# A graph layer with routed experts: x loaded first, edge index work between the tiles, bias added in SBUF

## The diff under test

The loads of x go first on SyncE's queue; the edge index loads move to ScalarE's queue, and fills on GpSimd move to VectorE and get smaller. The first 10 tiles of x are normalised as a group, the other 15 as a second; the index work, the weights of the edge encoder and the sources' columns are done between the tiles of the projection. The last table stores are of 3 and 2 tiles. The attributes are stored in two halves, the second during the pass. The first and second part of a tile's split go to ScalarE. The bias is broadcast into SBUF once and added to the reloaded x by three accumulating transfers on GpSimd's queue, behind the last gather; `x_bias` is gone.

```diff
+STORES = ((0, 5), (5, 5), (10, 5), (15, 5), (20, 3), (23, 2))
+FIRST = 10
+XPARTS = ((0, 8), (8, 8), (16, 9))
+SEL_AT = 15
...
         def _(sp):
-            sp.wait_ge(s_pad, 5)
...
             for g in range(XG):
...
-            sp.dma_start(x_bias[:, :], gnn_bias.partition_broadcast(NODES)).then_inc(s_bias, 16)
+            sp.dma_start(bias_b[:, :], gnn_bias.partition_broadcast(P)).then_inc(s_bias, 16)
...
+            for w0, n in STORES:
+                sp.wait_ge(s_hf, w0 + n)
+                sp.dma_start(node_tab[w0 * P:(w0 + n) * P, :].rearrange("(w p) c -> p w c", p=P),
+                             hf_all[:, w0:w0 + n, :]).then_inc(s_tab, 16)
...
+            store_attributes(0)
+            sp.wait_ge(s_logs[0], 16 * (2 + NPROD))
             for q in range(NQ):
+                if q == 2:
+                    store_attributes(1)
+                if q == KC // 4:
+                    sp.wait_ge(s_logs[1], 16 * NPROD)
...
             sp.wait_ge(s_hd, NK)
-            sp.wait_ge(s_biased, 16)
-            sp.dma_start(xs[:, 0:NW - 1, :], x_bias[0:(NW - 1) * P, :].rearrange("(w p) c -> p w c", p=P)).then_inc(s_xb, 16)
+            for i, (w0, n) in enumerate(XPARTS):
+                whole_n = min(w0 + n, NW - 1) - w0
+                sp.dma_start(xs[:, w0:w0 + whole_n, :], x[w0 * P:(w0 + whole_n) * P, :].rearrange("(w p) c -> p w c", p=P)).then_inc(s_x[i], 16)
...
         def _(pool):
-            pool.wait_ge(s_bias, 16)
-            pool.dma_start(x_bias[:, :], x[:, :], accum_op=ALU.add, max_dma_last_dim=8192).then_inc(s_biased, 16)
...
+            pool.wait_ge(s_bias, 16)
+            for i, (w0, n) in enumerate(XPARTS):
+                pool.wait_ge(s_x[i], 48 if i == len(XPARTS) - 1 else 32)
+                pool.dma_start(xs[:, w0:w0 + n, :], bias_b[:, :].unsqueeze(1).broadcast_to([P, n, C]), accum_op=ALU.add).then_inc(s_xb[i], 16)
...
         def _(act):
+            def keep_attributes(kb):
+                act.wait_ge(s_selps, 5 + kb)
+                for c in range(EF):
+                    act.activation(ea_r[kb][:, c, :], bank[ATTR_BANKS[kb][c]][0:KC, 0:EB], ACT.Copy)
+                for c in range(EF):
+                    a = act.activation(ea_bf[kb][:, c, :], bank[ATTR_BANKS[kb][c]][0:KC, 0:EB], ACT.Copy)
+                a.then_inc(s_attr_sb, 1)
+            def split_hi(w):
+                hi = h_parts[:, w, 0, :].rearrange("p (h d) -> p h d", h=H)
+                act.activation(hi, hf_all[:, w, H:HALL].rearrange("p (h d) -> p h d", h=H)[:, :, 0:D], ACT.Copy).then_inc(s_hi, 1)
+            def split_mid(w):
+                act.wait_ge(s_rest, w + 1)
+                act.activation(h_parts[:, w, 1, :], hr[:, w % 2, :], ACT.Copy).then_inc(s_mid, 1)
...
         def _(pe):
             for w in range(NW):
                 if w + 1 < NW:
                     turn_window(w + 1)
                 project(w)
+                if w == SEL_AT:
+                    place_blocks()
+            place_dst()
...
+            place_attributes(0)
...
+            place_attributes(1)
...
         def _(dve):
+            for w in range(FIRST):
+                window_stats(w)
+            spread_of_x(0, FIRST)
+            scale_of_x(0, FIRST, 1)
             for w in range(NW):
                 normalise(w)
+                if FIRST + 2 * w < NW:
+                    window_stats(FIRST + 2 * w)
+                if FIRST + 2 * w + 1 < NW:
+                    window_stats(FIRST + 2 * w + 1)
+                if w == 7:
+                    spread_of_x(FIRST, NW)
+                if w == 9:
+                    scale_of_x(FIRST, NW, 2)
+                if w == 10:
+                    block_ends()
+                if w in (11, 12):
+                    block_steps(w - 11)
+                if w in (13, 14):
+                    block_floats(w - 13)
+                if w == 14:
+                    dve.sem_inc(s_sel, 1)
+                if w == 17:
+                    step_windows()
+                if w == 18:
+                    step_sources()
...
+            step_targets()
+            keys()
+            split_attributes(0)
+            split_attributes(1)
...
-            def split(w):
...
+            def split_rest(w):
+                dve.wait_ge(s_hi, w + 1)
+                dve.tensor_tensor(hr[:, w % 2, :]..., rows, hi, ALU.subtract).then_inc(s_rest, 1)
+            def split_lo(w):
+                dve.wait_ge(s_mid, w + 1)
+                dve.tensor_tensor(h_parts[:, w, 2, :], hr[:, w % 2, :], h_parts[:, w, 1, :], ALU.subtract).then_inc(s_lo, 1)
```

More of the change, by code:

```diff
@@ L199, in bass_gnn_moe @@
         renc, at = part_of(work, at, [P, 2, 2, EB])
-        key_T, _ = part_of(work, 0, [P, SL])
+        key_T, _ = part_of(work, 0, [P, 2, 512])
         row_ring, at = part_of(work, 0, [P, RU, ROW])
@@ L294, in bass_gnn_moe @@
         s_hf = sem("s_hf")
-        s_split = sem("s_split")
+        s_hi = sem("s_hi")
+        s_rest = sem("s_rest")
+        s_mid = sem("s_mid")
+        s_lo = sem("s_lo")
         s_tab = sem("s_tab")
@@ L598, in _ @@
                 act.dma_start(we[:, :, EF], edge_b.rearrange("(a p) -> p a", p=P)).then_inc(s_wt, 16)
+            act.wait_ge(s_pad, 4)
+            full = (NB - 1) * EB
+            for t, v in ((dst_i, dst), (src_i, src)):
+                act.dma_start(t[:, 0, :], v[0:BC * EB].rearrange("(p e) -> p e", p=BC)).then_inc(s_edges, 16)
+                act.dma_start(t[0:BC - 2, 1, :], v[BC * EB:full - EB].rearrange("(p e) -> p e", p=BC - 2)).then_inc(s_edges, 16)
+                act.dma_start(t[BC - 2:BC - 1, 1, :], v[full - EB:full].rearrange("(a e) -> a e", a=1)).then_inc(s_edges, 16)
+                act.dma_start(t[BC - 1:BC, 1, 0:EDGES - full], v[full:EDGES].rearrange("(a e) -> a e", a=1)).then_inc(s_edges, 16)
+            whole = dst[0:full].rearrange("(t e) -> t e", e=EB)
+            with nc.allow_non_contiguous_dma("one word per block"):
+                act.dma_start(prev_i[1:BC - 1, 0:1], whole[0:BC - 2, EB - 1:EB]).then_inc(s_edges, 16)
+                act.dma_start(prev_i[BC - 1:BC, 0:1], whole[BC - 2:BC - 1, EB - 1:EB]).then_inc(s_edges, 16)
+                act.dma_start(prev_i[0:BC - 2, 1:2], whole[BC - 1:NB - 3, EB - 1:EB]).then_inc(s_edges, 16)
+                act.dma_start(prev_i[BC - 2:BC, 1:2], whole[NB - 3:NB - 1, EB - 1:EB]).then_inc(s_edges, 16)
             act.wait_ge(s_wps, 1)
@@ L720, in _ @@
                     relu(T)
+                if T + 3 == 20:
+                    act.wait_ge(s_logs[1], 16 * NPROD)
+                if T + 3 < NW:
+                    split_hi(T + 3)
+                if T + 2 < NW:
+                    split_mid(T + 2)
                 if 0 <= T - BACK < NK:
@@ L853, in _ @@
             t.then_inc(s_wps, 1)
[L854 to L872, removed]
-                for a in range(2):
-                    t = mm(bank[1][0:KC, kb * EB:(kb + 1) * EB], sel[:, a, kb * KC:(kb + 1) * KC], dst_f[:, a, :], start=a == 0, stop=a == 1)
-            t.then_inc(s_selps, 1)
-            for c in range(EF):
-                for kb in range(2):
-                    for a in range(2):
-                        t = mm(bank[4 + c][0:KC, kb * EB:(kb + 1) * EB], sel[:, a, kb * KC:(kb + 1) * KC],
-                               ea_f[:, a, :].rearrange("p (e c) -> p c e", c=EF)[:, c, :], start=a == 0, stop=a == 1)
-                t.then_inc(s_selps, 1)
             def turn_window(w):
@@ L897, in project, with place_blocks, place_dst, place_attributes @@
                 t.then_inc(s_hps, 1)
-            pe.wait_ge(s_src, 2)
+            def place_blocks():
+                pe.wait_ge(s_sel, 1)
+                for a in range(2):
+                    t = mm(bank[4][:, 0:NKP], block_no[:, a:a + 1].broadcast_to([BC, P]), sel[:, a, :], start=a == 0, stop=a == 1)
+                t.then_inc(s_selps, 1)
+                for j in range(2):
+                    for a in range(2):
+                        t = mm(bank[5][:, j * NKP:(j + 1) * NKP], src_f[:, a, j * P:(j + 1) * P], sel[:, a, :], start=a == 0, stop=a == 1)
+                t.then_inc(s_selps, 1)
+            def place_dst():
+                for j in range(2):
+                    for a in range(2):
+                        t = mm(bank[6][:, j * NKP:(j + 1) * NKP], dst_f[:, a, j * P:(j + 1) * P], sel[:, a, :], start=a == 0, stop=a == 1)
+                t.then_inc(s_selps, 1)
+                for kb in range(2):
+                    for a in range(2):
+                        t = mm(bank[7][0:KC, kb * EB:(kb + 1) * EB], sel[:, a, kb * KC:(kb + 1) * KC], dst_f[:, a, :], start=a == 0, stop=a == 1)
+                t.then_inc(s_selps, 1)
+            def place_attributes(kb):
+                for c in range(EF):
+                    for a in range(2):
+                        t = mm(bank[ATTR_BANKS[kb][c]][0:KC, 0:EB], sel[:, a, kb * KC:(kb + 1) * KC],
+                               ea_f[:, a, :].rearrange("p (e c) -> p c e", c=EF)[:, c, :], start=a == 0, stop=a == 1)
```

(95 more changed lines are left out.)

240 lines of the change are left out of this document (119 added, 121 removed).

## What the kernel has to compute

```python
edge_index = jnp.stack([src, dst])
x = x + gnn(layernorm(x), W, a_src, a_dst, edge_W, edge_b, bias, edge_attr_3, edge_index)
x = x + ffn(layernorm(x)[None], router..., expert...)[0]

def gnn(x, W, a_src, a_dst, edge_W, edge_b, bias, edge_attr, edge_index):
    h = (x @ W.T).reshape(n, 8, 32)
    h_src, h_dst = h[src], h[dst]
    alpha = einsum(h_src, a_src) + einsum(h_dst, a_dst)
    enc = relu(edge_attr @ edge_W.T + edge_b).reshape(-1, 8, 32)
    alpha = leaky(alpha + sum(enc * h_dst, -1))
    attn = segment_softmax(alpha, dst)
    return segment_sum(h_src * attn, dst).reshape(n, 256) + bias
```

## The kernel as it stood

| what | value |
|---|---|
| time, median of 3 runs | 1104.98 us (1103.16 to 1105.42) |
| the profiled execution's own time | 1101.57 us |
| its span | 1099.5 us |
| busy in the span | PE 849.9, DVE 746.5, ACT 528.0, POOL 609.4 us |
| first gather issued | 103.22 us |
| last gather issued | 696.22 us |
| first `finish` operation | 741.54 us |

### One profiled run, no edit

How to read it: one execution, slowest core, us unless ns; L and a number is a source line. 1 busy time by engine, 2 the same in 40 slices (tenths; PEclk the granted TensorE clock), 3 DMA queues, 4 the chain that set the end, 5 groups by cost and what they waited for, 6 DMA issues and landing times.

```text
span 1099.5 us, 21587 instructions
## 1 busy us (share of the span) xinstructions
PE 849.9 (77%) x4994; PEld 600.5 (55%) x4995; DVE 746.5 (68%) x2073; ACT 528.0 (48%) x1549; POOL 609.4 (55%) x598
## 2 busy tenths in 40 slices
PE   1786576999999999999999998865533019999991
PEld 0572333676666666666666665542321018888881
DVE  3754898988988988998999897878482303433331
ACT  1053223676675776776776665653213103333330
POOL 2002775777777777777777777200036633555552
PEclk9896677999989999999999998995555559999996
DMA  6259443544545544545544444524006423656665
GB/s 165 67 136 248 144 120 104 142 137 136 141 125 141 141 127 138 141 130 139 142 129 141 138 126 127 163 64 138 0 30 215 143 94 60 97 92 98 96 97 140
DMA packets 84697, 136.10 MB, mean 124 GB/s; under 512 B 16719, under 2 KB 60106, under 8 KB 84539
## 3 DMA queue, kind: packets, MB, share of 16 engines
q0 software_dynamic: 32576, 79.13, 30.6%
q1 hardware_dynamic: 50667, 55.58, 17.0%
q10 hardware_dynamic: 1360, 0.27, 0.1%
HBM read 109.30 MB, written 35.24 MB: 131 GB/s over the span
## 4 chain that ended last, share of the span: by engine, by line
PE 40%; DMA 13%; DVE 11%; issue 9%; POOL 5%; ACT 2%; DVEq 1%; POOLq 0%; SPq 0%; ACTq 0%
PE banks L1000 14%; DMA result<-msg,work 10%; PE banks L947 10%; PE banks L958 4%; PE banks L935 4%; POOL ring L531 3%; DMA expert_rows<-work 3%; PE banks L1040 2%; DVE work L1306 2%; DVE msg L1316 2%; POOL result L569 1%; DVE fwd L1333 1%; PE banks L1035 1%; PE banks L981 1%; POOL expert_rows L546 1%
## 5 line engine op out<-in xcount | busy, mean ns | idle before, releaser
L531 POOL DMA_INDIRECT ring<-node_tab,src_col x440 | 452.4, 1028 | 165.5 <-issue 127.1
L1000 PE MATMUL banks<-msg,hot 128*128 128x264 f32 x880 | 253.8, 414 | 6.8 <-DVE msg L1316 5.6
L1306 DVE SCALAR_TENSOR_TENSOR work<-work,a_col,banks 128x256 f32<-128x256 f32 x440 | 190.6, 474 | 52.1 <-ACT work L646 32.7
L947 PE MATMUL banks<-hotT,big 128*128 128x256 bf16 x1320 | 196.9, 286 | 17.7 <-DVE big L1286 15.8
L1000 PEld LDWEIGHTS banks<-msg,hot 128*128 128x128 f32 x880 | 153.7, 195 | 49.8 <-DVE msg L1316 30.0
L947 PEld LDWEIGHTS banks<-hotT,big 128*128 x1320 | 133.0, 101 | 55.1 <-issue 29.2
L646 ACT ACTIVATE work<-banks 128x512 f32<-128x512 f32 x220 | 128.9, 587 | 62.5 <-DVE work L1306 31.3
L1316 DVE TENSOR_TENSOR msg<-ring,ex 128x528 f32<-128x528 f32 x220 | 153.3, 697 | 0.0
L659 ACT ACTIVATE xn<-iota_free,drel_col 128x128 f32<-128x128 f32 x440 | 150.0, 390 | 0.0
L569 POOL DMA_INDIRECT result<-msg,work x60 | 94.1, 1569 | 95.2 <-DMA result<-msg,work 65.3
L1079 PE MATMUL banks<-big,ring 128*128 128x256 f32 x488 | 117.0, 383 | 1.3 <-ACT big L810 1.3
(11 more groups left out here) (283 smaller groups left out, 999.6 us busy)
## 6 DMA issues: line engine op xcount, KB each, us to landing
drel_b<-drel_log SPq DMA_DIRECT2D x55, 256.0 KB, 3.5
ring<-expert_rows SPq DMA_DIRECT2D x32, 264.0 KB, 2.8
ring<-node_tab,src_col POOLq DMA_INDIRECT x440, 3.2
ring<-in_L_ffn_expert_w_dram SPq DMA_DIRECT2D x18, 256.0 KB, 6.1
node_tab<-ring SPq DMA_DIRECT2D x5, 680.0 KB, 17.8
x_bias<-in_L_gnn_bias_dram SPq DMA_DIRECT2D x1, 3125.0 KB
x_bias<-in_x_dram POOLq DMA_DIRECT2D x1, 3125.0 KB, 21.6
out_dram<-result SPq DMA_DIRECT2D x1, 3125.0 KB, 11.8
```

Source lines behind the costliest of these rows:

```text
L531: pool.indirect_dma_start(out=gath[:, k % RING, j, :], out_offset=None, in_=node_tab[:, :], in_offset=bass.IndirectOffsetOnAxis(ap=src_col ...
L947: t = mm(bank[2 + k % 2][:, half * EB:(half + 1) * EB], flat(h_parts[:, ds(w, 1), s, half * P:(half + 1) * P]), hotT[:, k % 4, :], start=s ...
L1000: t = mm(bank[4 + m % 2][:, 0:CA], hot[:, m % 3, j, :], msg[:, m % 3, j, :], start=j == 0, stop=j == 1)
L1306: t = dve.scalar_tensor_tensor(prod[:, k % NPR, half, :], renc[:, k % 2, half, :], a_col[:, half, 1:2], bank[2 + k % 2][:, half * EB:(half ...
```

## Forecast, written ahead of the run

The prediction took one long chain to set the start and the gathers (580 us) to set the pace afterwards. 25 us of opening plus about 10 of early steps made 35 us and 1070 us, range 1057 to 1087.

## On the chip

New time over old: 0.9848, so faster.

| | before | after |
|---|---|---|
| time, median of 4 runs each, us | 1105.2 (1103.16 to 1105.48) | 1087.97 (1082.35 to 1094.02) |
| the profiled execution's own time; its span, us | 1101.57; 1099.5 | 1082.35; 1080.5 |
| VectorE, ScalarE busy in the span, us | 746.5, 528.0 | 725.8, 547.2 |

The ratio after to before is 0.9848, with an interval of 0.9801 to 0.9894. The kernel is faster by some 17 us, 1.5%: half of the 35 us forecast. The profiled execution of after is the fastest of its four, 5.6 us under their median; that of before lies 3.6 us under its own.

The account below looks back on a forecast made before the run.

Parts of the forecast that it names:

- 35 us forecast: Whole kernel: the end moves by something between 25 and 46 us, taken as 35; faster was given 0.94.
- The start: Ahead of the edge pass: first tile normalised near 15 us, gathers start near 57, pass opens near 84, 25 us earlier.
- the terms named for the opening: Ahead of the pass: projection ends near 51 us, then columns, keys, attribute splits and key turning, about 17 us in series.
- One long chain that sets the start: Ahead of the edge pass: one chain, from VectorE's 12.1 us wait for edge attributes, delays the first split to 109.5 us.
- About 10 us more from the early steps: Early edge pass: two of four split operations per tile leave VectorE, 0.3 us each over 25 tiles, giving about 10 us.
- An end that moves by 25 to 46 us: End of kernel: moves between the pass opening's 25 us and the gathers' 46 us, as gathers then set the pace.
- The lower bound: End of kernel: it moves by at least 25 us, the amount by which the pass was to open earlier.
- The bias transfers: Behind the gathers: they have until 741.5 us and, at 21.6 us for the same bytes, just fit.
- The way to slower: Before `finish`: three accumulating transfers in series at 21.6 us each hold it back some 38 us, for 1108 us; slower 0.03.
- The sum: Whole kernel: 25 us from the opening and about 10 from the early steps make 35 us, hence 1070 us.

## Afterwards

### Why the prediction was half right

**The main cause.** The kernel is faster because the edge pass opens 26.6 us earlier, at 83.2 us instead of 109.8. (It opens when VectorE writes the first remainder of a tile's split, that is the tile less its bf16 rounding.) It took both halves of the change: with the bias part alone undone the pass opened at 104.1 us and the kernel took 1106.05 us, 1.0014 of before; with the bias part alone, in the old order of work, it opened at 112.2 us and the kernel took 1107.96 us, 1.0019. The gain in time is smaller, 19.0 us in the profiled spans: 26.6 from the opening, less 1.0 in the early steps (from the opening to the first message), 0.3 from there to the last lookup product (VectorE's product of the looked-up rows and the edge encoding) and 8.0 in the drain (from there to the first operation of `finish`), plus 1.7 behind it.

**The start, near in its times, in part by luck.** That the first tile would be normalised near 15 us (measured 17.7), gathers start near 57 us (55.8) and the pass open near 84 us (83.2) held within 3 us. But the terms named for the opening don't make 84: the projection was to end near 51 us (52.6 measured) with about 17 us of work in series behind it, which is 68. Measured were 30.6 us behind it.

**One long chain that sets the start: wrong.** There were two. The second ran through SyncE's queue, where the broadcast of the bias to 3125 rows in HBM held the next issue for 42.2 us and put all table and attribute stores behind it. The forecast counted only on a faster landing of the last table store once the bias transfers were gone. That the opening came out right all the same is luck: the change shortens both chains.

**About 10 us more from the early steps: the step that failed.** The forecast took two of four split operations off VectorE and counted their time as gained (0.3 us each over 25 tiles are 15 us, of which it took 10). VectorE did lose 17 us of work there (69.2 to 52.5 us), yet the stretch from the opening to the first message went from 78.8 to 79.8 us. The operations moved to ScalarE stand in its order ahead of the next relu (of the edge encoding), and wait for a remainder that stands on VectorE behind the products of the last relu: ScalarE waited 41.5 us for remainders. With the same operations on the same engines, but the whole split one step further ahead, the stretch took 61.6 us and the kernel 1065.88 us; some of that can have come through TensorE's granted clock, 0.80 over the stretch instead of 0.73. With the split wholly on VectorE in the changed kernel it took 94.0 us, and the kernel 1101.54. So the move to ScalarE was worth something; the order of the changed kernel hid it.

**An end that moves by 25 to 46 us: wrong at both ends.** The gathers do set the pace from the first message on (510.2 us to the last lookup product, 509.9 before). But the lead of the gathers counted for nothing: slots 15 to 27 of their ring still hold projected tiles, GpSimd waited 33.0 us for the splits there, and the first message came 25.6 us earlier, not 46. The lower bound fell in the drain, which the sum did not have: 51.0 us instead of 43.0. Some 3.2 us of it are a late gather. The reload of x was issued 0.6 us behind the last gather (1.8 us before), and ScalarE read that gather 6.7 us behind its issue instead of 3.8; with the reload held back until those rows were read it was 3.9 us and the drain 47.3 us, though no gain in the whole time is shown. The other 4.7 us are in the last 22 messages, which took 43.0 us instead of 38.3 with the bias transfers beside them, and 39.1 us in the changed kernel with the bias made in HBM as before. Why a message is slower there is open.

**The bias transfers, right that they fit, wrong that they cost nothing.** They landed in 13.1 and 14.6 us and were done some 20 us ahead of `finish`. The way to slower, three of them in series at 21.6 us each, did not come: nobody waited for their landing. But the sum put them at nothing, and the last messages took some 4 us longer beside them.

**The sum.** 25 us of opening and 10 of early steps made 35 us and 1070 us. Measured were 26.6 and −1.0, then −0.3 in the pass, −8.0 in the drain and +1.7 behind it, and 1087.97 us, just above the range's end of 1087.

### What to carry to other kernels

When operations move from a busy engine to an idle one, write down both engines' order in one step and follow the waits around: if they close a circle, the work that was moved can save nothing until it is done one step further ahead (here 79.8 us against 61.6 for the same operations). Before a start is shortened, look for a second chain of the same length, on the queues too: here either half of the change alone left the time where it was (1106.05 and 1107.96 us). And what starts earlier, or is added, may meet something new: look at which transfers stand next to the last gather of a pass and beside its last messages, even where nobody waits for them.

### What the hardware showed

A queue of transfers can be held by one that was already issued. The broadcast of 1 KB to 3125 rows of HBM took 0.91 us to issue, and the issue behind it, of a small vector, took 42.2 us (42.87 us in the changed kernel with the bias put back into HBM, 0.43 us where the bias was broadcast to 128 partitions of SBUF instead). In the kernel before, with that broadcast in flight, the mean DMA share was low and level (windows of 30 to 45 and 45 to 66 us; the last three numbers are granted clock, DMA share and GB/s):

```profile
30.00:45.00 15.00, 14.42 (x50) 9.73 (x48) 9.82 (x28) 0.00 (x0) 0.00 (x0) 1.00 0.30 65
45.00:66.00 21.00, 13.73 (x62) 10.68 (x63) 16.49 (x40) 7.83 (x30) 0.00 (x0) 0.84 0.30 69
```

With the bias part alone put into that kernel, the share in the same windows was 0.00 and 0.10.

The Trainium skill's page "DMA: Bandwidth & Descriptors", in its section "Why a DMA increments its semaphore by 16 and not by 1", says that a transfer uses the largest number of engines up to 16 that divides the slowest dimension of both its patterns. For 3125 rows that is 5 of 16, or 0.31 (an estimate by that rule), and the trace agrees with its share of 0.30.

A gather of 128 rows came late beside a 3 MB reload, by when the reload was issued. From the last gather's issue to ScalarE's read of it it took 3.8 and 3.9 us in two kernels that issued the reload 1.8 us behind the gather, and 3.9 us with the reload held; 6.7 to 7.1 us in three that issued it 0.6 us behind; and 8.6 and 9.2 us in two that issued it 1.0 us ahead.

Messages went slower beside accumulating transfers into SBUF that none of them waited for: 1.52 us a step with a transfer of 1152 KB in flight, 1.20 us behind its landing, in the same kernel and both at a granted clock of 1.00 (2.4 GHz).
